# Full-row products without a reader in the run-in of layer 2's attention heads

## What was changed

In the run-in the product without a reader takes all 128 rows of `w3hi` as both operands instead of 48 rows of Q and K. Four such products, written to the bank of the output, stand ahead of the first score, and one more in each of the first two steps (`LAG` is 2).

```diff
-        def ahead_of_scores(t, h, c):
-            r = 64 * h
-            pe.matmul(self.score[2 - 2 * h][:, :], self.Q[0][r:r + self.SPLIT, t * P:(t + 1) * P],
-                      self.K[0][r:r + self.SPLIT, c * C:(c + 1) * C], start=True, stop=True)
+        def fill(bank):
+            pe.matmul(bank[:, :], self.full[:, 0:P], self.full[:, 3 * C:4 * C], start=True, stop=True)
 
         def score(m, k, h, c, place):
             u, r = m % self.SLOTS, 64 * h
             v = 4 * (TB * m + k) + place
             if k == 0 and place == 0:
+                if m == 0:
+                    for i in range(4):
+                        fill(self.ob)
                 pe.wait_ge(self.shifted, 8 * 16 * (m + 1))
...
                         elif m < 0 and self.there(mr):
-                            ahead_of_scores(tr, 1 - phase, c)
+                            fill(self.score[2 * phase])
+                    if m == 0 and k < self.LAG:
+                        fill(self.ob)
...
-        heads.side, heads.first, heads.tokens = side(s), first, tokens
+        heads.side, heads.first, heads.tokens, heads.full = side(s), first, tokens, g["w3hi"]
```

## The program it belongs to

```python
qkv = (h @ Wqkv.T + bqkv).reshape(B, N, num_heads, hd, 3)      # hd = 16
q, k, v = (jnp.moveaxis(qkv[..., i], 2, 1) for i in range(3))
energy = jnp.einsum('bhqd,bhkd->bhqk', q, k)
att = jax.nn.softmax(energy, axis=-1) / D ** 0.5
out = jnp.einsum('bhqk,bhkd->bhqd', att, v)
```

## Where the time went without the edit

| | |
|---|---|
| time, median of 3 runs | 1889.25 us (1888.72 to 1890.21) |
| the profiled execution's own time | 1889.76 us |
| its span | 1888.0 us |
| mean granted TensorE clock | 0.952 |
| TensorE busy | 1750.5 us (93%) |
| VectorE busy | 1431.1 us (76%) |
| ScalarE busy | 1151.4 us (61%) |

### One profiled run, no edit

One profiled execution on the slowest core, in us unless ns is written; L12 is line 12 of the kernel. 1 busy time (PEld: TensorE's weight loads), 2 busy tenths in 40 slices (PEclk: granted clock), 3 DMA queues, 4 the chain that ended last, 5 costly groups with the idle time before them and its releaser, 6 DMA issues. The chain is left out here.

```text
span 1888.0 us, 37453 instructions
## 1 busy us (share of the span) xinstructions
PE 1750.5 (93%) x14461; PEld 1156.5 (61%) x14461; DVE 1431.1 (76%) x2470; ACT 1151.4 (61%) x2061; POOL 758.1 (40%) x674
## 2 busy tenths in 40 slices
PE   7999999998999999998999699999999999994697
PEld 4776589797533333345777455566666666483597
DVE  5666755764779999987887688788888888566795
ACT  3333333533168888876677577777777777543486
POOL 3456630374140401001666555554454544305244
PEclk8999999999769999998999899999999999997699
DMA  5000000201523211312779945455556565125463
GB/s 165 1 1 28 15 1 1 68 1 56 174 71 106 55 41 44 66 32 73 226 229 280 245 99 123 117 114 124 117 120 146 145 146 138 30 95 179 116 201 65
DMA packets 196193, 191.28 MB, mean 101 GB/s; under 512 B 64496, under 2 KB 154352, under 8 KB 195760
## 3 DMA queue, kind: packets, MB, share of 16 engines
q1 hardware_dynamic: 190768, 180.50, 35.8%
q0 software_dynamic: 3072, 4.20, 1.3%
q10 hardware_dynamic: 2176, 4.19, 0.6%
HBM read 121.20 MB, written 67.37 MB: 100 GB/s over the span
## 5 line engine op out<-in xcount | busy, mean ns | idle before, releaser
L1623 POOL TENSOR_SCALAR l3h_prob<-l3h_prob,l3h_inv 128x1024 f32<-128x1024 f32 x256 | 283.4, 1119 | 286.2 <-DVE l3h_inv L1583 286.2
L1823 DVE TENSOR_REDUCE l2h_nm<-l2h_rowb 128x1 f32<-128x1024 f32 x256 | 302.9, 1217 | 23.4 <-PE l2h_rowb L1755 22.3
L1576 DVE TENSOR_REDUCE l3h_nmax<-l3h_score 128x1 f32<-128x1024 f32 x256 | 309.4, 1214 | 13.4 <-PE l3h_score L1513 8.9
L1874 ACT ACTIVATE l2h_pT<-l2h_score 128x512 f32<-128x512 f32 x512 | 273.8, 598 | 53.4 <-PE l2h_score L1771 34.9
L1606 ACT ACTIVATE l3h_prob<-l3h_score,l3h_nmax 128x1024 f32<-128x1024 f32 x256 | 282.2, 1112 | 3.6 <-DVE l3h_nmax L1576 3.4
L1568 DVE COPY l3h_pT<-l3h_ring 128x512 f32<-128x512 f32 x256 | 175.5, 686 | 96.2 <-PE l3h_ring L1526 96.2
L1538 PE MATMUL l3h_out<-l3h_pT,l3h_vs 128*64 128x512 f32 x1024 | 247.3, 604 | 0.8 <-ACT l3h_osb L1599 0.8
L1570 ACT ACTIVATE l3h_pT<-l3h_ring 128x512 f32<-128x512 f32 x256 | 154.0, 602 | 140.0 <-PE l3h_ring L1526 140.0
L1526 PEld LDWEIGHTS l3h_ring<-ident,l3h_prob 64*128 64x128 f32 x4096 | 158.9, 138 | 127.3 <-POOL l3h_prob L1623 111.7
L1526 PE MATMUL l3h_ring<-ident,l3h_prob 64*128 64x64 f32 x4096 | 176.3, 225 | 9.7 <-POOL l3h_prob L1623 8.0
L1785 PE MATMUL l2h_out<-l2h_pT,l2h_vs 128*32 128x256 f32 (+1 forms) x1792 | 160.9, 433 | 0.0
(11 more groups left out here) (484 smaller groups left out, 4168.8 us busy)
## 6 DMA issues: line engine op xcount, KB each, us to landing
q3first<-l_q SPq DMA_DIRECT2D x64, 256.0 KB, 4.4
l3h_Q<-l_q SPq DMA_DIRECT2D x64, 256.0 KB, 4.1
l_q<-l3qkv_hi SPq DMA_DIRECT2D x16, 512.0 KB, 5.3
l_q<-l3qkv_lo SPq DMA_DIRECT2D x16, 512.0 KB, 4.5
l_k<-l3qkv_hi SPq DMA_DIRECT2D x16, 512.0 KB, 4.6
l_k<-l3qkv_lo SPq DMA_DIRECT2D x16, 512.0 KB, 3.3
k3first<-l_k SPq DMA_DIRECT2D x64, 128.0 KB, 4.4
l3h_vs<-l_v SPq DMA_DIRECT2D x32, 256.0 KB, 2.8
```

The costliest lines, as they stand in the source:

```text
L1576: dve.tensor_reduce(self.nmax[:, g % 4:g % 4 + 1], self.score[g % 2][:, :], AX.X, ALU.max, negate=True).then_inc(self.maxes, 1)
L1623: pool.tensor_scalar(self.prob[:, q, :], self.prob[:, q, :], self.inv[:, q:q + 1], self.vscale, ALU.mult, ALU.mult).then_inc(self.scaled, 1)
L1823: dve.tensor_reduce(self.nm[:, mr % 2, at:at + 1], self.rowb[h][:, :], AX.X, ALU.max, negate=True).then_inc(self.maxes, 1)
L1874: act.activation(self.pT[:, g % 4, h, c * C:(c + 1) * C], self.score[v % 3][:, :], ACT.Exp).then_inc(self.exps, 1)
```

## Timing with the edit

New time over old: 1.0204, so slower.

The changed kernel takes 1927.2 us (1925.42 to 1936.87, 4 runs), the kernel before 1889.73 us beside it: a ratio of 1.0204, interval 1.0178 to 1.023, that is 37.5 us slower. The profiled execution spans 1926.3 us (before: 1888.0).

What follows compares the result with a forecast made beforehand. It took TensorE's half clock as the loss in the first turns, with VectorE pacing the run-in: 10.2 + 0.5 - 1.0, called about 9.5 us, less one for a short dip, 8.5, giving 1880.8 us, range 1877.5 to 1891.

Steps and rivals of the forecast that it cites:

- Four 512-column products in series take 0.9 us a maximum at full clock: Run-in, per VectorE maximum: four TensorE products in series were estimated at 0.9 us at 2.4 GHz, fitting under 1.22 us.
- A stretch with these products keeps the clock, or gets it back within a few microseconds: Run-in and first turn: full clock expected, since a dense stretch elsewhere restored it within microseconds; 1 us allowed for a dip.
- its second half: Layer 2's run-in before the change: the clock was said to be 0.50 in its second half and through the first turn.
- The prediction's own sum, 10.2 + 0.5 - 1.0: Whole gain: 10.2 us lost in the first turns, plus 0.5, less 1.0 for added products, given as about 9.5 us.
- The strongest way to the other side: Run-in: clock falls anyway, four products take 1.7 us per maximum, adding about 12 us, 1901 us; chance of slower 0.15.
- The six products at the first scores cost about 1 us: Four products ahead of the first score and two in the first steps: about 1.3 us of TensorE, 1.0 on the path.
- the first turns have 10.2 us to give back: First two turns of scores: they took 50.8 us instead of 40.6 at full clock, so 10.2 us are lost.
- VectorE sets the pace of the run-in before the change: Run-in: VectorE's 24 maxima took 28.6 us with 2.2 us idle; faster TensorE saves at most about 1 us there.

## Review

### Why the prediction was wrong

The main cause: in the run-in TensorE changed its row count at every product, 48 rows, 128, 48, 128, and across each change the next product, its weights included, starts only when the one under way is nearly through. A product then takes 0.43 us at full clock and 0.72 us at half clock, where like products start about 0.23 and 0.43 us apart. So the maximum of VectorE, ahead of which four of them stand, comes every 2.89 us instead of every 1.22. Over 24 maxima the run-in grew from 30.0 to 71.3 us; the program took 37.5 us more. The 0.20 and 0.29 us that a change adds are close to the records of one weight load, 0.18 to 0.19 us at full clock and 0.28 to 0.29 at half. That fits a load that is no longer hidden behind the product ahead of it, but no run separates the load from the rest of the passage.

- *Four 512-column products in series take 0.9 us a maximum at full clock and stay under VectorE's 1.22.* This is the step that failed. It priced products by their columns alone, which is right for like products (0.23 us each), and put the change of row count between them at nothing. At full clock the alternating products came 0.43 us apart, 1.72 us a maximum. The same products with the two row products first and the two 128-row ones behind, so with half the changes, took 1.32 us a maximum at full clock, and the program 1889.51 us, against 1891.8 for the kernel before; cut into 64-row halves, with no change of row count, they took 1.13 us and the program 1881.75 us. With the 128-row products cut to 64 columns, but alternating still, the program took 1908.74 us, against 1892.57 for the kernel before: the run-in still grew from 30.0 to 53.4 us where hardly a column was added.
- *A stretch with these products keeps the clock, or gets it back within a few microseconds.* It failed too. The clock fell to 0.50 (1.2 GHz) about 1 us into the run-in, and stayed there for 82 us in which the records call TensorE wholly busy. With the grouped order and with the halves it held at 1.00 through the run-in. It fell, though, before the change as well, with no change of row count there, so the runs do not show that the changes are what brings it down. The half clock alone is not the cause, since the run-in before the change had it too: it was at 0.50 from about 495.6 us on, for 25 of its 30.0 us (the prediction read this as its second half). What costs is the half clock on top of the changes, and this is the larger part of the loss: 24 maxima at 1.72 us would be 41.3 us, 12 more than the 29.3 of VectorE; at 2.89 us they are 69.4, another 28. The four products ahead of the first score add 2.0. (The prediction's own sum, 10.2 + 0.5 - 1.0, is 9.7 and not 9.5 us; that changes nothing here.)
- *The strongest way to the other side: half clock and four products in series, 1.7 us a maximum, 12 us, 1901 us.* The direction was this one, but the size went by columns again: 0.72 us a product was measured, not 0.43, and so 2.89 us a maximum instead of 1.7.
- *The six products at the first scores cost about 1 us and the first turns have 10.2 us to give back.* The first part was too small, as they ran at half clock: with these six products alone the first score came 2.7 us later, and the program took 1888.99 us. In return the full clock came 12 us after the first score instead of 29, and the first two turns took 45.3 us instead of 50.8. The 10.2 us themselves were read rightly: where the clock held, the first two turns took 41.0 us, 9.8 fewer.
- *VectorE sets the pace of the run-in before the change.* This held: at full clock with 64-row halves the run-in still took 29.6 us, so only the first turns gained.

Of the profiled executions' difference of 38.3 us, the run-in accounts for 41.3 and the first two turns give back 5.7. The 2.7 us that are left are spread: 0.3 before the stage, 1.5 in layer 3's heads (553.4 us from first to last score product against 551.9), the rest between and behind these; no run was made on them.

At full clock the starts stand 0.43 us apart across a change of row count and about 0.23 us apart between like products. The Trainium skill, in "TensorEngine Tiling (Array Packing)", section "Key Properties", says that changing the tiling mode, not merely the tile, drains TensorE. The traces agree, if products of 48 and of 128 rows are two such modes: across each change the next product and its weights wait. The page's section "Restrictions and Gotchas" says that different row tiles cannot use the same PSUM bank at the same time; the two 64-row halves were given a bank each for that reason, and no run here shows what happens otherwise.

### What to carry to other kernels

A product put in to keep TensorE's clock should have the same row count as its neighbours (or, in halves, use the array in the same row tiling), or stand in a group of its own kind: price it by the distance between starts that a trace shows across such a change, not by its columns. In a stretch with two tilings, count the changes per step first; here four per maximum took 1.72 us at full clock, and two took 1.32. A busy share of 100% in the records is no sign that the clock will hold: here it stood at 0.50 for 82 us of such a stretch.

### What was unexpected of the hardware

- A change of row count costs even where the second product is short: 64 columns on 128 rows took 0.35 us at half clock, of which 64 columns at 1.2 GHz are 0.05 by estimate.
- Alternating 128-row products did not delay the fall of the clock: it came about 1 us into the run-in in one trace and 4 us in another, against 5 us with pairs of 48-row products. Nor did the work of the first turn always bring it back quickly: it came back 29 us after the first score without the six products, in the kernel before and in the one with the run-in's products alone, and 12 us after it with them, in the changed kernel and in the one with the six alone. Why it came sooner with them is open.
- The same kernel varies from run to run with its mean clock: 1877.37 us at 0.967 to 1895.85 us at 0.958 with the halves, and 1886.54 us at 0.952 to 1901.39 us at 0.945 in 25 runs of the kernel before. With the six products alone it stayed within 1886.56 to 1890.43 us. A part of this lies ahead of the heads: the shortest run with the run-in's products alone (1918.14 us) reached them 9 us earlier than the trace of the changed kernel, with a mean clock of 0.99 instead of 0.97 in its first 430 us.
